# V products over four key tiles at once, from a ring of six tiles of probabilities

### What does this kernel compute?

```python
scores = jnp.einsum('bhqd,bhkd->bhqk', Q, K) / np.sqrt(dh).astype(np.float32)
x = scores.transpose(0, 2, 1, 3).reshape(b * s, h, s)
x = lax.conv_general_dilated(x, conv_w, window_strides=(1,), padding=[(KS // 2, KS // 2)],
                             dimension_numbers=('NCW', 'OIW', 'NCW'))
x = x + conv_b[None, :, None]
scores = x.reshape(b, s, h, s).transpose(0, 2, 1, 3)
weights = jax.nn.softmax(scores, axis=-1)
out = jnp.einsum('bhqk,bhkd->bqhd', weights, V).reshape(b, s, e)
return out @ Wo.T + bo
```

### Which lines change?

Three constants change. A block of V products now takes four key tiles instead of two (four blocks in each head instead of eight), the ring of probabilities has six places instead of four, and VectorE copies the finished head out after the subtraction of tile 9 of the next head instead of tile 5. The first block of a head now comes behind the score tile 19 (before, 11), the following ones 16 tiles apart (before, 8), and the last block of a head behind tile 3 of the next one, as before.

```diff
-PRING = 4
+PRING = 6
...
-PV_STEP = 2
+PV_STEP = 4
 PVS = NT // PV_STEP
-COPY_AT = 5
+COPY_AT = 9
```

### Where does the old version spend its time?

How to read it: one execution, slowest core, us unless ns; L and a number is a source line. 1 busy time by engine, 2 the same in 40 slices (tenths; PEclk the granted TensorE clock), 3 DMA queues, 4 the chain that set the end, 5 groups by cost and what they waited for, 6 DMA issues and landing times. The chain is left out here.

```text
span 1560.1 us, 24027 instructions
## 1 busy us (share of the span) xinstructions
PE 1474.7 (95%) x8797; PEld 665.7 (43%) x8797; DVE 1214.7 (78%) x2213; ACT 1046.0 (67%) x1198; POOL 554.2 (36%) x333
## 2 busy tenths in 40 slices
PE   6798999999999999999999999999999578899997
PEld 4333333333334343333433333434345255566655
DVE  5577888888888888888888888888878778855464
ACT  2676677777777777777777777777767544455564
POOL 0750615234260606153342606061000024455654
PEclk9799999999999999999999999999999879999999
DMA  2000100001000000000110000100212000000000
GB/s 38 0 4 7 11 8 7 8 8 11 8 8 8 8 10 9 8 7 8 8 11 8 8 7 8 11 8 8 61 35 82 1 1 1 2 8 1 7 7 7
DMA packets 28598, 18.08 MB, mean 12 GB/s; under 512 B 12872, under 2 KB 25424, under 8 KB 28496
## 3 DMA queue, kind: packets, MB, share of 16 engines
q1 hardware_dynamic: 28496, 16.76, 7.8%
HBM read 15.64 MB, written 1.11 MB: 11 GB/s over the span
## 5 line engine op out<-in xcount | busy, mean ns | idle before, releaser
L626 DVE TENSOR_TENSOR probs<-score_pv_ps,shift 128x512 f32<-128x512 f32 x1024 | 666.1, 686 | 198.3 <-PE score_pv_ps L493 194.2
L588 ACT ACTIVATE probs<-probs,cb 128x1024 f32<-128x1024 f32 x512 | 587.4, 1147 | 196.5 <-DVE probs L626 192.9
L491 PE MATMUL score_pv_ps<-q_hi,kc_hi 128*128 128x512 f16 x1024 | 390.3, 381 | 7.1 <-ACT shift L559 4.2
L492 PE MATMUL score_pv_ps<-q_lo,kc_hi 128*128 128x512 f16 x1024 | 388.9, 380 | 0.0
L493 PE MATMUL score_pv_ps<-q_hi,kc_lo 128*128 128x512 f16 x1024 | 388.6, 380 | 0.0
L554 ACT ACTIVATE dif_abs<-max_ps 128x1024 f32<-128x1024 f32 x248 | 251.9, 1016 | 119.4 <-PE max_ps L449 117.8
L613 DVE CUSTOM_DVE_ANT_0 dif_abs<-max_ps,dif_abs 128x1024 f32<-128x1024 f32 x248 | 300.9, 1213 | 0.5 <-ACT dif_abs L554 0.5
L503 PE MATMUL score_pv_ps<-probs,vpad 128*32 128x512 f32 x2048 | 246.2, 598 | 2.0 <-ACT probs L588 2.0
L434 POOL COPY cb<-cb_all 128x2 f32<-128x2 f32 x15 | 2.8, 187 | 628.9 <-ACT probs L588 628.8
L491 PEld LDWEIGHTS score_pv_ps<-q_hi,kc_hi 128*128 128x128 f16 x1024 | 99.7, 97 | 233.6 <-DVE probs L626 139.3
L746 POOL TENSOR_TENSOR a_lo<-a,a_hi 128x512 f16<-128x512 f32 x128 | 148.4, 1165 | 133.1 <-ACT a_hi L809 126.1
(11 more groups left out here) (194 smaller groups left out, 1454.4 us busy)
## 6 DMA issues: line engine op xcount, KB each, us to landing
shift<-shift_rows SPq DMA_DIRECT2D x60, 128.0 KB, 3.9
kc_scratch<-L_ffn_W_down SPq DMA_DIRECT2D x2, 1024.0 KB, 5.4
x<-L_attn_query SPq DMA_DIRECT2D x4, 256.0 KB, 4.7
out<-x SPq DMA_DIRECT2D x16, 64.0 KB, 1.7
shift_rows<-negmax SPq DMA_DIRECT2D x60, 1.0 KB, 2.8
taps_all<-L_attn_conv_w SPq DMA_DIRECT2D x8, 3.0 KB, 2.4
w_raw<-L_attn_Wq SPq DMA_DIRECT2D x1, 64.0 KB
w_raw<-L_attn_Wk SPq DMA_DIRECT2D x1, 64.0 KB
```

The lines of the kernel that those rows point to most:

```text
L491: nc.tensor.matmul(dst, kc_hi[:, par, ks], q_hi[:, qs], start=True, stop=False)
L492: nc.tensor.matmul(dst, kc_hi[:, par, ks], q_lo[:, qs], start=False, stop=False)
L588: nc.scalar.activation(two, two, ACT.Exp, bias=cb[:, par, 0:1], scale=1.0 / SQD).then_inc(exp_done, 1)
L626: nc.vector.tensor_tensor(probs[:, (h * NT + kt) % PRING, c, :], score_bank(h, s), shift[:, par, c, :], ALU.add).then_inc(sub_done, 1)
```

### What were the times without the change?

| quantity | value |
|---|---|
| time, median of 3 runs | 1568.62 us |
| profiled execution, its own time | 1561.92 us |
| profiled execution, span of the core | 1560.1 us |
| PE busy, share of the span | 1474.7 us, 95% |
| DVE busy, share of the span | 1214.7 us, 78% |
| ACT busy, share of the span | 1046.0 us, 67% |
| V products (L503) | 246.2 us in 2048 records |
| subtractions (L626) | 666.1 us in 1024 instructions |
| maxima (L613) | 300.9 us in 248 instructions |

### What happened to the run time?

Change in run time: +3.4%.

The changed kernel takes 1620.59 us (1618.04 to 1624.08, 4 runs) against 1568.23 us of the kernel before in the same comparison: a ratio of 1.034, 95% interval 1.0315 to 1.0365. It is slower by some 52 us.

A forecast was written before the change was run, and what follows sets the result against it. TensorE was taken to bound the attention stage. Joined blocks gain 0.12 us per segment, the moved copy costs 0.45 us: +0.09 us a head, +1.3 us over fourteen, given back by first and last; 1568.5 us, range 1560 to 1576.

The forecast's parts named there:

- a joined block saves a turn-over: Attention stage, TensorE: one turn-over between score and V products saved per sixteen tiles, 0.24 us; 64 joined blocks could return about 15 us.
- VectorE falls behind over sixteen tiles: Sixteen-tile run: VectorE needs 3.54 us against TensorE's 3.46 per four tiles; TensorE waits some 0.12 us, segment gains 0.12.
- The copy holds VectorE for 0.98 us: Tenth tile of a sixteen-tile run: VectorE is already full, nearly all 0.98 us reaches TensorE; segment loses about 0.45 us.
- The strongest way to the slower side: Score banks come free 0.1 us later per segment, TensorE waits in every run: 1575 us over 64 segments; chance slower 0.26.
- The way to the faster side: VectorE keeps up in the joined runs and the time falls towards 1556 us; chance of faster 0.34.
- No change in sum: Whole kernel: fourteen heads cost +1.3 us, first and last give back about 1.3; 1568.5 us, chance within 0.2% 0.40.

### Why was the prediction wrong?

The main cause of the 3.4%: the finished head's copy on VectorE was moved to a moment at which GpSimd is in a sum of 4.5 us, and it does not finish until that instruction has ended. It is recorded with 3.58 us instead of 0.32 in 13 of 16 heads, TensorE runs out of score banks for 3.5 us, and its granted clock is at the lower level for 3.4 us or more afterwards; the turn that opens a head, from its predecessor's last V block to its own first one, grows by 4.7 us (18.15 to 22.85). With the copy written as a sum over an axis of length one, which runs beside GpSimd, and all else as changed, the kernel takes 0.998 of the time before (0.9964 to 0.9995): the whole loss of 55 us (spans of 1616.2 and 1561.0 us) hangs on this one instruction. The opening turn falls from 22.85 to 18.58 us by it; of these 4.27 us the copy's own record explains 3.28 (3.58 - 0.30). The remaining 1.0 us goes with the lower clock. With GpSimd's sums cut into two instructions each, the clock stays up, and nothing remains: the turn is 1.12 us longer than with the re-written copy, and the copy's record 1.13 us. In the changed kernel itself, four of the 13 turns have the lower level for 6.8 us instead of 3.4, and take 24.0 to 24.1 us instead of 22.5 to 22.9.

Point by point:

- *TensorE bounds the stage, and a joined block saves a turn-over of some 0.24 us, of which VectorE gives half back.* Right in its sum: a run of sixteen tiles without a copy takes 17.62 us against 17.74 before, the forecast 0.12 us less. The 0.24 us stands in the trace too. Counted from the score product ahead of a block to the one behind it, a block of before takes 2.17 us (613.71 to 615.88), and a joined one 3.89 us (633.00 to 636.89). Less the 0.21 us of the score product itself, that is 2 x 1.96 = 3.92 us against 3.68.
- *VectorE falls behind over sixteen tiles and TensorE waits a little at the end of the run.* Right: of the 0.24 us a run of sixteen tiles keeps 0.12. VectorE's maxima in the joined run start 3.54 us apart (644.76 and 648.30), the pace that was forecast. The score products of the joined run start late at two places, by 0.04 us (646.65) and 0.07 us (650.18), both times with the weight load waiting for a subtraction. That three banks would be too few for a large part of the loss is refuted by the run with the other form of the copy.
- *The copy holds VectorE for 0.98 us; at its new place nearly all of it reaches TensorE, and the opening turn loses about 0.45 us.* This is the step that failed. That the place leaves no room was right: with the re-written copy, which takes 0.30 us, the opening turn took 18.58 us, 0.43 more than the 18.15 before. But the 0.98 us (0.7 of transposition, 0.3 of copy) was read at the old place and carried to the new one as if it belonged to the instruction. At the new place the copy alone takes 3.58 us.
- *The strongest way to the slower side: banks that come free 0.1 us later in each run, 1575 us.* The wrong danger and too small; the range ended at 1576 us. The way to the faster side, VectorE keeping up and 1556 us, did not come either: the delays of 0.04 and 0.07 us are there, and the re-written copy brought 1563.25 us.
- *No change in sum, 1568.5 us.* That is what the change is worth without the collision: 0.998 with the re-written copy and 0.9985 (0.9972 to 0.9999) with the copy at its old place, against a measured 1.034.

The trace of before held the warning, but no step of the prediction weighs what GpSimd does. Some 4.7 us behind the copy's old place GpSimd begins the first of two sums of 4.5 us, and one of the sixteen old copies, in the first head with a copy, took 1.79 us, with a GpSimd product in progress (162.43 to 164.41 us; the copy ended at 164.50):

```profile
162.43 1.98 POOL L424 TENSOR_SCALAR kc_scratch<-kT,taps 128x2048 f32<-128x2048 f32 x1
...
162.71 1.79 DVE L634 COPY U<-oT 128x144 f32<-128x144 f32 x1
...
596.93 4.55 POOL L427 TENSOR_TENSOR kc_scratch<-kc_scratch 128x2048 f32<-128x2048 f32 x1
```

The rule is in the Trainium skill, page "SBUF — State Buffer", section "SBUF: two separate sides": VectorE shares one of its two pairs of ports with GpSimd, and where a VectorE instruction takes that pair, whichever of the two starts first has it "for the whole instruction; the other fully blocks". Section "Who interferes with whom" of that page adds that a plain copy can take that pair and that a reduction on this chip never does. The traces agree: four plain copies in four kernels ended 0.08 to 0.09 us after the GpSimd instruction in progress (recorded with 0.95, 1.43, 3.58 and 3.60 us), and the reduction ran in 0.30 us within one.

### What carries over to other kernels?

An instruction's time belongs to its moment as well as to its shape: before one is moved, read what every other engine does at the new moment, GpSimd above all when a VectorE copy is moved. Here a record ten times longer than the same shape took elsewhere was a wait in disguise; where you meet one, compare its end with the ends on the other engines. Where the two must overlap, put the copy between GpSimd's short steps, cut the long GpSimd instruction, or use a form of VectorE that runs beside it.

### What was not expected of the hardware?

- The held copy shows as busy time, not as idle: VectorE's busy time went from 1214.7 to 1241.2 us, and in the views of waits GpSimd is not named for the copy, nor for the subtractions behind it.
- After TensorE's waits of 1.35 us (GpSimd's sums cut in halves) and 1.46 us (the kernel before, only its copy moved into a sum) the granted clock stayed at 1.00. With each of the 13 waits of 3.5 us it fell to its lower level, for 3.4 or 6.8 us. Waits in between were not run.
- The same 0.3 us copy cost the old kernel 1.0% at the wrong moment and the new one 3.4%. In the old kernel TensorE had just left a V block when the held copy began, and its free banks gave it 2.8 us more of products (605.82 to 608.61 us); in the new one 0.7 us were left (621.45 to 622.19 us).
